# Two-layer transformer kernel: each causal mask product covers 64 columns instead of 128

**Profiler page.** The page is one execution under the profiler, slowest core; times in us unless marked ns, Lnnn a source line. Parts: engine busy times, 40 slices in busy tenths (PEclk is TensorE's granted clock), DMA queues, the critical chain, the costliest instruction groups (busy, mean ns, idle before and its releaser), DMA issues.

```text
span 849.8 us, 14596 instructions
## 1 busy us (share of the span) xinstructions
PE 709.6 (83%) x5094; PEld 359.4 (42%) x5094; DVE 606.4 (71%) x1353; ACT 450.6 (53%) x922; POOL 207.0 (24%) x211
## 2 busy tenths in 40 slices
PE   4418878888989979998989989999896889799980
PEld 1117323232232325464544433333333547699870
DVE  7624899899898856577684876878742496888724
ACT  4110333552836757764535437787775265387751
POOL 7900000000000273040404002000000057366770
PEclk9555668695987979998977959899999789599995
DMA  6998320101001011132413003000001401244435
GB/s 155 152 218 161 82 45 1 45 1 44 11 1 54 1 54 29 39 71 57 89 41 74 26 16 73 2 1 2 2 2 54 145 28 50 60 58 66 66 34 153
DMA packets 58946, 48.08 MB, mean 57 GB/s; under 512 B 5753, under 2 KB 52601, under 8 KB 58393
## 3 DMA queue, kind: packets, MB, share of 16 engines
q1 hardware_dynamic: 48122, 37.41, 18.1%
q0 software_dynamic: 10752, 9.73, 7.7%
HBM read 27.92 MB, written 19.00 MB: 55 GB/s over the span
## 4 chain that ended last, share of the span: by engine, by line
PE 53%; DVE 21%; DMA 10%; issue 6%; ACT 4%; POOL 3%; SPq 2%; ACTq 0%; POOLq 0%; DVEq 0%
PE bank L1658 15%; PE bank L1643 12%; DVE part_max L1173 10%; PE bank L1624 6%; DMA acc_d<-arena,add_to 4%; DMA k_d<-arena 3%; PE bank L1585 3%; ACT arena L982 2%; PE bank L1628 2%; PE bank L1647 2%; PE bank L1575 2%; PE bank L1717 2%; PE bank L1706 1%; POOL acc_d L914 1%; PE bank L1757 1%
## 5 line engine op out<-in xcount | busy, mean ns | idle before, releaser
L1173 DVE TENSOR_REDUCE part_max<-bank 128x1 f32<-128x512 f32 (+3 forms) x640 | 352.3, 602 | 82.7 <-PE bank L1624 40.5
L982 ACT ACTIVATE arena<-bank 128x512 f32<-128x512 f32 (+3 forms) x640 | 295.7, 538 | 205.1 <-PE bank L1643 148.9
L1624 PE MATMUL bank<-k_stack,q_stack 60*128 60x512 bf16 (+3 forms) x640 | 201.6, 407 | 49.8 <-DVE part_max L1173 26.9
L1643 PE MATMUL bank<-q_stack,k_stack 60*128 60x512 bf16 (+3 forms) x640 | 174.8, 379 | 11.7 <-ACT arena L982 6.7
L1658 PE MATMUL bank<-arena,v_aug 128*32 128x512 f32 (+3 forms) x1280 | 159.2, 571 | 0.8 <-ACT arena L982 0.8
L1643 PEld LDWEIGHTS bank<-q_stack,k_stack 60*128 60x128 bf16 x640 | 46.5, 95 | 161.1 <-ACT arena L982 139.0
L1624 PEld LDWEIGHTS bank<-k_stack,q_stack 60*128 60x128 bf16 x640 | 53.4, 97 | 119.5 <-DVE part_max L1173 84.6
L1628 PE MATMUL bank<-hide_q,ident_b 64*128 64x128 bf16 x512 | 72.4, 242 | 0.0
L914 POOL DMA_INDIRECT acc_d<-arena,add_to x39 | 61.2, 1569 | 35.4 <-ACT arena L1062 27.3
L894 POOL DMA_INDIRECT sums_d<-arena,token_of x16 | 25.4, 1590 | 152.3 <-DVE arena L1305 148.7
L1628 PEld LDWEIGHTS bank<-hide_q,ident_b 64*128 64x128 bf16 x512 | 47.8, 106 | 19.5 <-issue 7.0
(11 more groups left out here) (269 smaller groups left out, 816.2 us busy)
## 6 DMA issues: line engine op xcount, KB each, us to landing
arena<-in_fc_dram SPq DMA_DIRECT2D x32, 256.0 KB, 2.9
q_stack<-q_d SPq DMA_DIRECT2D x8, 384.0 KB, 7.3
rows_d<-arena SPq DMA_DIRECT2D x3, 890.5 KB, 7.0
lay1b<-rows_d SPq DMA_DIRECT2D x13, 205.5 KB, 2.9
acc_d<-zeros SPq DMA_DIRECT2D x2, 1088.0 KB
q_stack<-in_w_dram SPq DMA_DIRECT2D x1, 2048.0 KB, 9.2
arena<-acc_d SPq DMA_DIRECT2D x8, 256.0 KB, 4.9
q_d<-arena SPq DMA_DIRECT2D x4, 384.0 KB, 7.9
```

The costliest lines, as they stand in the source:

```text
L982: act.activation(probsT[:, n % NP, lo:QC], bank[2 + n % 3][:, lo:QC], ACT.Exp).then_inc(probsT_ready, 1)
L1173: dve.reduce_max(part_max[:, k % 3, j % 2 * (G // 2) + j // 2, a, kc:kc + 1], bank[MAX_BANKS[n % 3]][:, 0:w], AX.X).then_inc(max_read, 1)
L1624: mm = pe.matmul(bank[MAX_BANKS[n % 3]][:, 0:w], q_stack[rows, c, slot, P * a:P * (a + 1)], k_stack[rows, g, QC * kc:QC * kc + w], start=T ...
L1643: mm = pe.matmul(bank[2 + n % 3][:, lo:QC], k_stack[rows, g, P * kt:P * (kt + 1)], q_stack[rows, c, slot, lo:QC], start=True, stop=True)
```

**Old kernel.**

- median of 3 runs: 851.34 us
- the profiled execution's own time: 851.57 us
- span of the profile: 849.8 us
- TensorE products busy: 709.6 us (83%), 5094 products
- TensorE weight loads busy: 359.4 us (42%)
- VectorE busy: 606.4 us (71%)
- ScalarE busy: 450.6 us (53%)
- GpSimd busy: 207.0 us (24%)
- TensorE's mean granted clock: 0.839 of full speed

**Reference program.**

```python
scores = jnp.einsum('bhgqd,bhkd->bhgqk', qg, k) * scale
rel = jnp.arange(S)[None, :] - jnp.arange(S)[:, None]
bias = slopes.reshape(KVH, G, 1, 1) * rel
causal = jnp.tril(jnp.ones((S, S), dtype=bool))
bias = jnp.where(causal, bias, -jnp.inf)
attn = jax.nn.softmax(scores + bias[None], axis=-1)
out = jnp.einsum('bhgqk,bhkd->bhgqd', attn, v)
...
# then Wo, times silu of a routed 16-expert FFN, and the residual;
# layer 2: an RWKV recurrence, times silu of a top-2 of 8 expert FFN
```

**Change tried.** The two mask products of a diagonal square no longer both cover its 128 columns with half of the contraction each. The first covers the columns 0 to 63, the second 64 to 127. Their right operand is one triangle of 64 rows by 64 columns for both; the left operands, of 64 rows by 128 columns as before, give every row of the square the row of the triangle that it needs: an identity for the half of the rows that the triangle crosses, and for the other half either nothing or a pattern that hides the whole row. The products and their weight loads stay the same in number. GpSimd writes the new constants with sixteen selections instead of nine, and four clearings instead of three. The planner's estimate for a diagonal product loses `STREAM * P`, with `STREAM` 1/2200 us.

```diff
--- before.py
+++ after.py
@@ -146,7 +146,7 @@
                 k, kt = self.quads[m]
                 width = QC - max(0, P * kt - QC * self.chunks[k][1])
                 diagonal = kt >= TPC * self.chunks[k][1]
-            done = self.on_half(j % 2, start, STREAM * width + (2 * STREAM * P + 0.03 if diagonal else 0.01))
+            done = self.on_half(j % 2, start, STREAM * width + (STREAM * P + 0.03 if diagonal else 0.01))
             if kind == "max":
                 self.max_read[n] = self.on_vector(done, 0.147 + 1.05e-3 * width)
                 if n == self.last_max[k]:
@@ -368,9 +368,10 @@
         bqs = sb("bqs", [D, 1])
         rwT = sb("rwT", [D, E0])
         ident = sb("ident", [P, P])
-        ident_b = sb("ident_b", [P, 2, P], BF16)
-        hide_q = sb("hide_q", [P, 2, P], BF16)
-        hide_k = sb("hide_k", [P, 2, P], BF16)
+        rank_q = sb("rank_q", [P, 2, P], BF16)
+        rank_k = sb("rank_k", [P, 2, P], BF16)
+        hide_q = sb("hide_q", [P, HALF], BF16)
+        hide_k = sb("hide_k", [P, HALF], BF16)
         ones_row = sb("ones_row", [1, P])
         zeros = sb("zeros", [P, ACCW])
         bn = sb("bn", [P, TT, 6])
@@ -799,15 +800,22 @@
                     link(last)
                     pool.dma_start(rows_d.rearrange("n (a b) -> a n b", a=TT), const_rows).then_inc(const_rows_out, 16)
                 elif n == 1:
-                    pool.memset(ident_b[:, :, :], 0.0)
-                    pool.memset(hide_q[:, :, :], 0.0)
-                    link(pool.memset(hide_k[:, :, :], 0.0))
-                    for at, turn, base in ((slice(0, P), 0, 0), (slice(0, HALF), 1, HALF), (slice(HALF, P), 1, 0)):
-                        for out, op, fill, step in ((ident_b, ALU.not_equal, 1.0, -1), (hide_q, ALU.is_ge, HIDDEN, -1),
-                                                    (hide_k, ALU.is_ge, HIDDEN, 1)):
-                            last = pool.affine_select(out=out[at, turn, :], in_=out[at, turn, :], compare_op=op, fill=fill,
-                                                      base=-step * base, pattern=[[step, P]], channel_multiplier=-step)
-                        link(last)
+                    for zeroed in (rank_q[:, :, :], rank_k[:, :, :], hide_q[:, :], hide_k[:, :]):
+                        last = pool.memset(zeroed, 0.0)
+                    link(last)
+                    for at in (slice(0, HALF), slice(HALF, P)):
+                        for out, op, fill, base, step, rows in (
+                                (rank_q[at, 0, :], ALU.not_equal, 1.0, -1, -1, 1),
+                                (rank_q[at, 1, HALF:P], ALU.not_equal, 1.0, -1, -1, 1),
+                                (rank_q[at, 1, 0:HALF], ALU.is_ge, 1.0, -1, 0, 1),
+                                (rank_k[at, 0, 0:HALF], ALU.not_equal, 1.0, 1, -1, 1),
+                                (rank_k[at, 0, HALF:P], ALU.is_ge, 1.0, HALF - 2, 0, -1),
+                                (rank_k[at, 1, HALF:P], ALU.not_equal, 1.0, 1, -1, 1),
+                                (hide_q[at, :], ALU.is_ge, HIDDEN, -1, -1, 1),
+                                (hide_k[at, :], ALU.is_ge, HIDDEN, -1, 1, -1)):
+                            last = pool.affine_select(out=out, in_=out, compare_op=op, fill=fill, base=base,
+                                                      pattern=[[step, out.shape[1]]], channel_multiplier=rows)
+                    link(last)
                     pool.engine_nop().then_inc(consts_ready, 1)
             pool.wait_ge(const_rows_out, 16)
             for half in range(2):
@@ -1625,8 +1633,9 @@
                                    k_stack[rows, g, QC * kc:QC * kc + w], start=True, stop=True)
                     if diagonal:
                         for u in range(2):
-                            mm = pe.matmul(bank[MAX_BANKS[n % 3]][:, w - P:w], ident_b[mask_rows, u, :],
-                                           hide_q[mask_rows, u, :], start=False, stop=True, skip_group_check=True)
+                            lo_k = w - P + HALF * u
+                            mm = pe.matmul(bank[MAX_BANKS[n % 3]][:, lo_k:lo_k + HALF], rank_q[mask_rows, u, :],
+                                           hide_q[mask_rows, :], start=False, stop=True, skip_group_check=True)
                     mm.then_inc(max_ps, 1)
                 elif kind == "exp":
                     m, j = n // G, n % G
@@ -1644,8 +1653,9 @@
                                    q_stack[rows, c, slot, lo:QC], start=True, stop=True)
                     if diagonal:
                         for u in range(2):
-                            mm = pe.matmul(bank[2 + n % 3][:, lo:lo + P], ident_b[mask_rows, u, :],
-                                           hide_k[mask_rows, u, :], start=False, stop=True, skip_group_check=True)
+                            lo_q = lo + HALF * u
+                            mm = pe.matmul(bank[2 + n % 3][:, lo_q:lo_q + HALF], rank_k[mask_rows, u, :],
+                                           hide_k[mask_rows, :], start=False, stop=True, skip_group_check=True)
                     mm.then_inc(exp_ps, 1)
                 elif kind == "pv":
                     k, kt = quads[n]
```

**Effect.** The kernel needs nearly the same time, 0.43% more.

The changed kernel takes 856.21 us (median of 20 runs, 850.68 to 859.78) against 851.9 us of the kernel before (20 runs, 849.07 to 858.25). The ratio is 1.0043, 95% interval 1.0022 to 1.0063: slower by 0.4%, where 846 us had been forecast.

The account below looks back on a forecast made before the run. The prediction took TensorE to hold the attention most often, 53% of the chain of waits against VectorE's 21% and ScalarE's 4%. It summed 851.3 - 6.4 (masks) + 0.8 (setup) to about 846 us, range 838 to 854.

Parts of the forecast that it names:

- the new order: Order of products dealt out by the planner's changed constant: no readable sign, so no term in the sum.
- 6.4 for the masks: Attention's mask products: halving the columns each streams was to save 6.4 us of the chain of waits.
- 0.8 for the setup: Seven more GpSimd selections before the third chunk's inverse root: up to 1.75 us, mostly hidden behind DMA, 0.8 charged.
- a way to a slower outcome: Weight loads of 0.10 us set masks' pitch, engines wait longer, setup adds 1.75: 855 us; slower by over 0.2% got 0.20.
- from 0.27 to 0.22 us: A pair of mask products on TensorE at the fast clock, each product streaming 64 fewer columns, worth 0.025 us.
- 19%: Claimed cut in the time of a mask pair at the fast clock, applied to the masks' 34 us.
- the 34 us: Masks' share of the chain of waits: 2% for each of two scores, 4% of 849.8 us.

**Why the prediction was wrong.**

**The main cause.** The change edits one number in the planner's estimate, and the planner then deals out another order for all engines: 847 of 1662 steps stand at other places. That order is what made the kernel slower, at 856.2 us against 851.9. With the old estimate put back and the narrow masks kept, the kernel took 841.9 us, 10 us faster than before. With the new estimate alone and the wide masks, it took 859.5 us, 7.4 us slower.

**The step that failed.** The prediction named the new order and gave it "no sign that I can read", so it stood with zero in the sum that gave 846 us (851.3, less 6.4 for the masks, plus 0.8 for the setup), and the range of 838 to 854 us had no room for it. It was worth 7.4 us with the wide masks and 14.3 with the narrow ones, the largest term of all. The prediction also named a way to a slower outcome, 855 us: the masks gain nothing because their weight loads set the pace, the setup adds 1.75 us, and the new order, for about 2 us, leaves ScalarE and VectorE waiting longer. That this came near 856.2 is luck: the masks gained 10.3 us and the order cost 14.3. One part of it was right. With the narrow masks ScalarE sat idle ahead of its exponentials for 217.9 us in the new order and for 195.5 in the old one; VectorE, ahead of its maxima, for 76.3 and 76.8, so no longer.

**Where the order loses.** Some 11 of the 14.3 us lie in one stretch of 204 steps, between the ends of the sixth and the tenth of the attention's 16 chunks (a chunk is four heads by 512 queries): with only that stretch as in the old order the kernel took 845.1 us. There TensorE twice has too little to do, once while ScalarE runs the experts' first GELU and once while VectorE works through the row maxima of the tenth chunk's scores, and the granted clock falls from 1.00 to 0.50, from 2.4 to 1.2 GHz. Nearly the same products took 94.3 us at a mean clock of 0.82, where the old order with narrow masks took 83.2 us at 0.92; 8.4 of the 11.1 us between them are TensorE busy for longer. The old order lost its clock in the tenth chunk too, for about 14 us against 20, but not at the GELU, where the changed kernel lost it for another 14. In the changed kernel the clock turned from 1.00 to 0.50 after a wait of 2.4 us at the GELU; with only that stretch of the new order put into the old one, TensorE waited the same 2.4 us and stayed at 1.00. The Trainium skill (TensorE: Matmul & The Clock Gate, section "What's actually happening") says that the slow level is the default and that activity releases it; the first of these two traces agrees, and the second shows that this wait alone doesn't decide.

**What stays open.** Which steps of the stretch carry the loss. A hole made at the first GELU in the old order cost 5.2 us (847.0 against 841.9). Filling it in the new order, in two ways, with products whose maxima VectorE takes, gave 857.2 and 857.0 against 856.2, nothing back; and moving the experts' products behind the tenth chunk's maxima made it 861.4. The new stretch in the old order cost only 4.4 us (846.3). So places can't be priced one by one here. That the clock's fall is the cause and not a companion of the longer stretch was not tried apart. Why the order costs 14.3 us with the narrow masks and 7.4 with the wide ones isn't shown either. And only two values of the planner's number were run, so it isn't shown whether a lower estimate tends to a worse order or this one was an unlucky draw.

**The masks.** Here the mechanism was right and the size too small. A pair of masks did shrink from 0.27 to 0.22 us at full clock, as forecast, and 6.4 us were expected of that: 19% of the 34 us that the masks hold in the chain of waits. The old order with narrow masks gained 10.3, setup included. The 19% was right: the masks' busy time fell by 20%, from 125.9 to 100.8 us. At half clock a pair went from 0.42 to 0.31 us, twice the saving, but with the clock low for about a third of the time (2 x (1 - 0.839)) that makes an estimated 7 us of the 6.4. So the term that was too small is the 34 us to which the share was applied; what else the masks held up isn't shown. The mask's 128-column weight load didn't stand in the way: the second mask of a pair, with a load of its own, starts 0.03 us after the first, and both end 0.03 us after one alone would (0.22 against 0.19), while such a load's own record is 96 ns in the middle case. By the Trainium skill's rule that a load takes its columns divided by 1.2 (same page, section "LDWEIGHTS (loading the stationary operand)") an estimate for 128 columns is 107 ns; the record is a little below that, and the trace doesn't show that time between two masks. A mode that loads such weights faster is described in the Trainium skill (same page, section "Weight-path perf modes — Fast Weight Load (FWL) and DoubleRow"); no run here shows whether it is on.

**The setup.** It was charged 0.8 us. The third chunk's inverse root started 0.6 us later (16.44 against 15.84), but the attention's first mask came at 58.4 us against 59.7, and at 59.1 with the narrow masks in the old order, so no cost of it is seen.

**What to carry to other kernels.**

When a planner fixes the order from estimated times, a new estimate of one product is a change to the whole order: measure the product and the order apart, by putting the old estimate back, before judging either. Here the narrow products were worth 10.3 us of gain and the order 7.4 us of loss by itself, 14.3 with the narrow products, and the version to keep is the narrow masks with the old number. A product's share of the chain of waits isn't a bound on what shrinking it gives, and don't expect to repair a dealt order by moving the steps around the longest wait.

**What the hardware showed that was not expected.**

The same wait of TensorE can cost its clock or not: after 2.40 us of waiting at the first GELU the changed kernel ran at a granted clock of 0.50 for at least 12 us, while the old order with only that stretch of the new one in it, also after 2.40 us, stayed at 1.00 for the 12 us behind it. A run without any such wait lost the clock too: in the new order with nine products of the tenth chunk's scores put ahead of the first expert's second product, TensorE waited for VectorE's maxima in short pieces and was busy for 3.24 of 5 us, the clock was 0.86 in these 5 us and 0.50 in the next 5.
